# Two edge groups per round, in the column halves of the TensorE array, with the one-hots stationary

## The edit

Two groups make a round, in 52 rounds. Group 0 of a round goes to columns 0 to 63 of the array, group 1 to columns 64 to 127, in turns. The one-hot is now stationary (64 columns) and a gathered row of all 256 features moves, so that the sum comes out as nodes by features. ScalarE copies it to `agg_rows`, TensorE turns it with two transposes (`settle`, laid behind the next round or before a `z` that needs it), and VectorE adds the two windows. The ring has 2 rounds instead of 4 groups, and is freed by rounds. The groups for `z` of a chunk are rounded up to whole rounds (47, 76, 93 become 48, 76, 94). In `table` one float buffer goes: the one-hot of tiles is made in bf16 in the list's own buffer and multiplied in place.

```diff
 W = 64
-RING = 4
+PAIR = 2
+NR = NG // PAIR
+RT = PAIR * G
+RING = 2
...
-READY = tuple(NG * t // NT + 2 for t in FIRST[1:NCH])
+READY = tuple(-(-(NG * t // NT + 2) // PAIR) * PAIR for t in FIRST[1:NCH])
...
-        onehot = sb("onehot", [LANES, 2 * G, W])
+        onehot = sb("onehot", [LANES, 2 * RT, W])
+        agg_rows = sb("agg_rows", [P, 2, D])
...
+        def rounds(items, settled):
+
+            out = []
+            for item in items:
+                if item[0] == "group":
+                    n, half = divmod(item[1], PAIR)
+                    if half + 1 < PAIR:
+                        continue
+                    out.append(("round", n))
+                    if n - 1 > settled:
+                        out.append(("settle", n - 1))
+                        settled = n - 1
+                    continue
+                if item[0] == "z" and settled < READY[item[1]] // PAIR - 1:
+                    settled = READY[item[1]] // PAIR - 1
+                    out.append(("settle", settled))
+                out.append(item)
+            return out
+
+        R0 = G0 // PAIR
+        PREFIX = rounds(PREFIX, -1)
+        EARLY = rounds(EARLY, R0 - 2) + [("settle", NR - 1)]
+        turns = (NR - RING - R0) // RING
+        LATE += [("rounds", R0, 0, turns)]
+        for n in range(R0 + RING * turns, NR):
+            LATE += [("round", n), ("settle", n - 1)]
+        LATE += [("settle", NR - 1), ("residual",)]
...
                 if k >= RING:
-                    pool.wait_ge(group_psum, num(q, k) - RING + 1)
+                    pool.wait_ge(group_psum, round_no(q, k) - RING + 1)
...
-                for j in range(G):
-                    pool.indirect_dma_start(out=msg[:, r * G + j, :], out_offset=None, in_=xn_rows,
+                        return idxr[:, r * RT + j:r * RT + j + 1]
+                for j in range(RT):
+                    pool.indirect_dma_start(out=msg[:, r * RT + j, :], out_offset=None, in_=xn_rows,
                                             in_offset=bass.IndirectOffsetOnAxis(ap=at(j), axis=0)
                                             ).then_inc(msg_in[r], 16)
 
-            def group(q, k):
-                if not isinstance(q, int) or k + RING < NG:
+            def round_(q, k):
+                if not isinstance(q, int) or k + RING < NR:
                     gather(q, k + RING)
...
+            def round_(q, k):
+                n = round_no(q, k)
+                act.wait_ge(group_psum, n + 1)
+                wait_from(act, turned_psum, n - 1)
+                act.activation(agg_rows[:, k % 2, :], bank[6 + k % 2][:, 0:D], ACT.Copy).then_inc(agg_rows_ready, 1)
...
-                g = num(q, k)
-                for j in range(G):
-                    ins = dve.tensor_scalar(onehot[:, k % 2 * G + j, :], iotaP[0:LANES, 0:W], rel_flat[:, bass.ds(g * G + j, 1)],
-                                            wt[:, bass.ds(g * G + j, 1)], ALU.is_equal, ALU.mult)
+                t = round_no(q, k) * RT
+                for j in range(RT):
+                    ins = dve.tensor_scalar(onehot[:, k % 2 * RT + j, :], iotaP[0:LANES, 0:W], rel_flat[:, bass.ds(t + j, 1)],
+                                            wt[:, bass.ds(t + j, 1)], ALU.is_equal, ALU.mult)
                 ins.then_inc(onehot_ready, 1)
 
-            def group(q, k):
-                g = num(q, k)
+            def round_(q, k):
+                dve.wait_ge(group_psum, round_no(q, k) + 1)
+                if not isinstance(q, int) or k + 2 < NR:
+                    onehots(q, k + 2)
+
+            def settle(q, k):
+                n = round_no(q, k)
                 if k == 0:
                     dve.wait_ge(xnT_ready, len(PAIRS))
-                dve.wait_ge(group_psum, g + 1)
-                if not isinstance(q, int) or k + 2 < NG:
-                    onehots(q, k + 2)
-                base = dve.value_load(basei[0:1, bass.ds(g, 1)], min_val=0, max_val=N - 1)
-                wait_from(dve, group_added, g)
-                window = aggT[:, :, bass.ds(base, W)]
-                dve.tensor_tensor(window, window, bank[6 + k % 2][:, :].rearrange("p (c n) -> p c n", c=KC)[:, :, 0:W],
-                                  ALU.add).then_inc(group_added, 1)
+                bases = [dve.value_load(basei[0:1, bass.ds(n * PAIR + h, 1)], min_val=0, max_val=N - 1) for h in range(PAIR)]
+                turned = bank[6 + k % 2][:, D:2 * D].rearrange("p (c h n) -> p c h n", c=KC, h=PAIR)
+                dve.wait_ge(turned_psum, n + 1)
+                for h in range(PAIR):
+                    wait_from(dve, group_added, n * PAIR + h)
+                    window = aggT[:, :, bass.ds(bases[h], W)]
+                    dve.tensor_tensor(window, window, turned[:, :, h, :], ALU.add).then_inc(group_added, 1)
...
-                    hot, val = tile_hot_all[:, 0:2 * n, 0:M], tile_val_all[:, 0:2 * n, :, 0:M]
+                    val = tile_val_all[:, 0:2 * n, :, 0:M]
+                    hot = val[:, :, 0, :]
                     if b > b0:
                         dve.wait_ge(list_psum, b)
                     dve.tensor_tensor(lane_hot_all[:, 0:2 * n, :], iotaP[0:TP, :].unsqueeze(1).broadcast_to([TP, 2 * n, P]),
                                       lanef_all[:, 0:2 * n].unsqueeze(2).broadcast_to([TP, 2 * n, P]), ALU.is_equal)
                     link(dve.tensor_tensor(hot, iotaM[0:TP, tl].unsqueeze(1).broadcast_to([TP, 2 * n, M]),
                                            tilef_all[:, 0:2 * n].unsqueeze(2).broadcast_to([TP, 2 * n, M]), ALU.is_equal))
-                    dve.tensor_scalar(val[:, :, 0, :], hot, lane_id[0:TP, :], None, ALU.mult)
                     for s in range(2):
                         ins = dve.tensor_tensor(val[:, s * n:(s + 1) * n, 1, :], hot[:, s * n:(s + 1) * n, :],
                                                 slot_id[0:TP, s, t0:t0 + n].unsqueeze(2).broadcast_to([TP, n, M]), ALU.mult)
-                    ins.then_inc(hot_ready, 1)
+                    link(ins)
+                    dve.tensor_scalar(hot, hot, lane_id[0:TP, :], None, ALU.mult).then_inc(hot_ready, 1)
...
-            def group(q, k):
-
-                g, r, b = num(q, k), k % RING, k % 2
-                pe.wait_ge(msg_in[r], (q + k // RING + 1) * (16 * G))
-                wait_from(pe, group_added, g - 1)
-                pe.wait_ge(onehot_ready, g + 1)
+            def round_(q, k):
+
+                n, r, b = round_no(q, k), k % RING, k % 2
+                pe.wait_ge(msg_in[r], (q + k // RING + 1) * (16 * RT))
+                wait_from(pe, group_added, (n - 1) * PAIR)
+                pe.wait_ge(onehot_ready, n + 1)
+                for j in range(G):
+                    for h in range(PAIR):
+                        ins = pe.matmul(bank[6 + b][h * W:(h + 1) * W, 0:D], onehot[:, b * RT + h * G + j, :], msg[:, r * RT + h * G + j, :],
+                                        start=(j == 0), stop=(j == G - 1))
+                ins.then_inc(group_psum, 1)
+
+            def settle(q, k):
+                pe.wait_ge(agg_rows_ready, round_no(q, k) + 1)
                 for c in range(KC):
-                    for j in range(G):
-                        ins = pe.matmul(bank[6 + b][:, c * 256:c * 256 + W], msg[:, r * G + j, c * P:(c + 1) * P],
-                                        onehot[:, b * G + j, :], start=(j == 0), stop=(j == G - 1))
-                ins.then_inc(group_psum, 1)
+                    ins = pe.transpose(bank[6 + k % 2][:, D + c * P:D + (c + 1) * P], agg_rows[:, k % 2, c * P:(c + 1) * P], ident[:])
+                ins.then_inc(turned_psum, 1)
```

More of the change, by code:

```diff
@@ L101, in build @@
         aggT = sb("aggT", [P, KC, N + W])
-        ring = sb("ring", [P, RING * G * D])
+        ring = sb("ring", [P, RING * RT * D])
         msg = ring[0:LANES, :].rearrange("p (s d) -> p s d", d=D)
@@ L133, in build @@
         flagi = sb("flagi", [1, 2], I32)
-        idxr = sb("idxr", [LANES, RING * G], I32)
+        idxr = sb("idxr", [LANES, RING * RT], I32)
         relq = sb("relq", [LANES, G])
@@ L181, in build @@
         lanef_all = sb("lanef", [TP, 2 * BT])
-        tile_hot_all = sb("tile_hot", [TP, 2 * BT, max(MT)])
         tile_val_all = sb("tile_val", [TP, 2 * BT, 2, max(MT)], BF16)
@@ L250, in build @@
         group_psum = sem("group_psum")
+        agg_rows_ready = sem("agg_rows_ready")
+        turned_psum = sem("turned_psum")
         group_added = sem("group_added")
@@ L287, in build @@
         y_stored = [sem(f"y_stored{s}") for s in range(2)]
-        yback_in = [sem(f"yback_in{s}") for s in range(RING * G // 2)]
+        yback_in = [sem(f"yback_in{s}") for s in range(RING * RT // 2)]
         res_ready = sem("res_ready")
@@ L335, in build @@
         MIX_LOADS, GNN_LOADS, FFN_LOADS = 9, 3, 6
-        FR = RING * G // 2
+        FR = RING * RT // 2
         PREFIX = []
@@ L425, in build @@
                 EARLY.insert(EARLY.index(("group", g)) + 1, mixrows.pop(0))
-        turns = (NG - RING - G0) // S4
```

(54 more changed lines are left out.)

## What the kernel has to compute

```python
xn = layernorm(x)
msgs = edge_weight[:, None] * xn[src]
agg = segment_sum(msgs, dst, num_segments=N)          # dst is sorted
h = relu(((1 + eps) * xn + agg) @ w1 + b1)
x = x + h @ w2 + b2 + mix(xn)                         # mix: q @ (k.T v / N), heads of 32
u = layernorm(x) * gamma + beta
top2 of u @ Wr + br, weights w = softmax(top2)
x = x + sum over the 2 experts e of w_e * (gelu(u @ W1[e] + b1[e]) @ W2[e] + b2[e])
```

## Where the time went without the edit

| | before |
|---|---|
| median of 3 runs | 930.71 us |
| profiled execution | 925.49 us, span 923.7 us |
| mean granted TensorE clock | 0.825 of full speed |
| TensorE busy with matmuls | 725.4 us (79%) |
| GpSimd busy | 519.4 us (56%) |
| VectorE busy | 354.8 us (38%) |
| ScalarE busy | 169.7 us (18%) |

### One profiled run, no edit

How to read it: one execution, slowest core, us unless ns; L and a number is a source line. 1 busy time by engine, 2 the same in 40 slices (tenths; PEclk the granted TensorE clock), 3 DMA queues, 4 the chain that set the end, 5 groups by cost and what they waited for, 6 DMA issues and landing times. The chain is left out here.

```text
span 923.7 us, 14291 instructions
## 1 busy us (share of the span) xinstructions
PE 725.4 (79%) x4138; PEld 633.7 (69%) x4139; DVE 354.8 (38%) x1322; ACT 169.7 (18%) x439; POOL 519.4 (56%) x568
## 2 busy tenths in 40 slices
PE   2499999888867869579999999679999789925870
PEld 1255777776766668578889788668988678825750
DVE  6411316333322245623333345533336522452542
ACT  3810100000000111011121124111224112631210
POOL 1273677777777534477776734477655534504732
PEclk9999867777775975569999997779999869975895
DMA  8551238333333222456676714466654556516862
GB/s 224 167 155 50 84 107 284 107 104 107 105 105 107 86 79 82 145 156 192 218 218 204 226 46 143 127 211 198 218 167 133 145 163 194 153 48 192 246 176 86
DMA packets 69106, 137.57 MB, mean 149 GB/s; under 512 B 13652, under 2 KB 32400, under 8 KB 68888
## 3 DMA queue, kind: packets, MB, share of 16 engines
q0 software_dynamic: 26112, 71.34, 26.7%
q1 hardware_dynamic: 31528, 54.90, 19.3%
q10 hardware_dynamic: 11376, 10.23, 3.3%
HBM read 116.60 MB, written 19.82 MB: 148 GB/s over the span
## 5 line engine op out<-in xcount | busy, mean ns | idle before, releaser
L643 POOL DMA_INDIRECT ring<-xn_rows,srct x416 | 394.6, 949 | 280.4 <-issue 126.6
L1292 PEld LDWEIGHTS bank<-onehot,ring 128*128 128x128 f32 x1664 | 257.4, 241 | 54.3 <-DMA ring<-xn_rows,srct 40.7
L1292 PE MATMUL bank<-onehot,ring 128*128 128x64 f32 x1664 | 261.0, 325 | 37.1 <-DMA ring<-xn_rows,srct 31.9
L931 DVE TENSOR_SCALAR onehot<-iotaP,rel,wt 128x64 f32<-128x64 f32 x416 | 106.0, 331 | 253.7 <-PE bank L1292 253.3
L1444 PE MATMUL bank<-w2e,hT 128*128 x528 | 138.4, 409 | 13.5 <-issue 9.9
L822 ACT ACTIVATE hT<-bank,b1T 128x128 f32<-128x128 f32 x312 | 89.0, 367 | 323.0 <-PE bank L1431 281.0
L1431 PE MATMUL bank<-xfTe,shared 128*128 128x128 f32 x1056 | 144.1, 294 | 3.0 <-DVE xfTe L1131 2.7
L1431 PEld LDWEIGHTS bank<-xfTe,shared 128*128 128x128 f32 x1056 | 138.1, 209 | 6.3 <-DVE xfTe L1131 3.9
L1444 PEld LDWEIGHTS bank<-w2e,hT 128*128 128x128 f32 x528 | 101.9, 203 | 31.6 <-issue 18.7
L674 POOL DMA_INDIRECT ue<-u_rows,tok_all x78 | 73.9, 948 | 42.0 <-issue 20.4
L1131 DVE TENSOR_SCALAR xfTe<-bank,gammaT,betaT 128x128 f32<-128x128 f32 x156 | 56.8, 405 | 104.7 <-PE bank L1418 104.7
(11 more groups left out here) (175 smaller groups left out, 461.8 us busy)
## 6 DMA issues: line engine op xcount, KB each, us to landing
shared<-in_W SPq DMA_DIRECT2D x66, 512.0 KB, 4.4
y_rows<-ye ACTq DMA_DIRECT2D x78, 128.0 KB
ring<-xn_rows,srct POOLq DMA_INDIRECT x416
w2e<-in_W SPq DMA_DIRECT2D x1, 4096.0 KB, 18.1
out<-xres SPq DMA_DIRECT2D x25, 112.0 KB
ue<-u_rows,tok_all POOLq DMA_INDIRECT x78, 3.4
b2e<-in_b SPq DMA_DIRECT2D x1, 1024.0 KB, 5.9
ring<-y_rows,backi POOLq DMA_INDIRECT x50, 3.1
```

The costliest lines, as they stand in the source:

```text
L643: pool.indirect_dma_start(out=msg[:, r * G + j, :], out_offset=None, in_=xn_rows, in_offset=bass.IndirectOffsetOnAxis(ap=at(j), axis=0)).t ...
L931: ins = dve.tensor_scalar(onehot[:, k % 2 * G + j, :], iotaP[0:LANES, 0:W], rel_flat[:, bass.ds(g * G + j, 1)], wt[:, bass.ds(g * G + j, 1 ...
L1292: ins = pe.matmul(bank[6 + b][:, c * 256:c * 256 + W], msg[:, r * G + j, c * P:(c + 1) * P], onehot[:, b * G + j, :], start=(j == 0), stop ...
```

## Expected

GpSimd's gathers were taken to set the pace through the first 250 us and to cap most later gains; 17 us gained less 12 us of waits made it 5 us faster, 926 us, range 905 to 952.

## Timing with the edit

Run time went up by 4.2%.

| | before | after |
|---|---|---|
| median | 930.7 us (925.6 to 936.7) | 970.35 us (969.49 to 970.71, 4 runs) |
| ratio to before, 95% interval | | 1.0422 (1.036 to 1.0485) |
| span of the profiled execution | 923.7 us | 968.9 us |
| mean granted TensorE clock | 0.825 | 0.826 |
| TensorE busy with matmuls | 725.4 us | 635.6 us |

First the page after, its costliest groups; in the earlier trace rows are two of them before, over a stretch.

A forecast was written before the change was run, and what follows sets the result against it.

The forecast's parts named there:

- gathers through GpSimd bound the first 250 us: Edge stage, first 250 us: GpSimd sets the pace at 1.23 us a gather; all 416 gathers stay, so nothing gained.
- the column halves probably overlap: TensorE's edge rounds: overlap, about two in three, costs 2.0 and 0.4 us a round against 3.8 us for two groups.
- the first layer of chunk 0 comes 7 us later: First routing waits for one group more, 5 us of gathers, and for the turned sum, 2 us.
- blocks of eight gathers and longer blocks of one-hots cost 5 us together: Ring freed in blocks of eight gathers, VectorE's one-hots in blocks of twice the length: estimated cost 5 us.
- a gain of 17 us: Stretches after 390 us: 5 us (390 to 530), 3 us (600 to 660), 9 us (660 to 740 and the like).
- The route named for a slower end: Halves do not overlap: 14 us over 24 rounds, with 12 us of waits 26 us, less hidden: about 950 us.

## Looking back

### Why the prediction was wrong

The main cause of the slowdown is GpSimd's order. The change makes it issue the eight gathers of a round in one block, of 8 x 1.25 us = 10 us, and the gathers that fetch the tokens of the expert tiles stand behind it. TensorE then runs out of tokens (50.8 us of waiting between the first expert tile and the first layer of chunk 2, against 8.7 us before); it reaches the next round late, and GpSimd, which may refill the ring only after that round, waits for it (87.1 us against 45.4 us). The number that shows it: with nothing but the gathers issued by four again, the changed kernel took 928.6 us instead of 970.4 us. The old kernel with nothing but its gathers in blocks of eight took 983.7 us instead of 930.0 us. In both pairs the profiled span moves with the time that GpSimd's ring gathers wait for the edge matmuls: 166.3 us of waiting in a span of 968.9 us against 124.8 us in 925.7 us, and 171.1 us in 983.3 us against 118.2 us in 923.7 us.

Point by point:

- Said: gathers through GpSimd bound the first 250 us, and nothing is gained there. Right. TensorE's matmul time from 60 us to the first layer fell from 206 to 152 us, and the first layer came later, not sooner.
- Said: the column halves probably overlap, and a round costs about 2.0 us and 0.4 us. Right. At full clock the 16 records of a round took 1.95 us, where eight records of the same 256 columns that use the whole array took 1.89 to 1.99 us, and the two transposes that turn the sum took 0.44 us. All in all the edge matmuls fell from 261.0 to 147.8 us busy. The Trainium skill, TensorEngine Tiling (Array Packing), section Key Properties, says that different tiles of the array can load weights and multiply in parallel; the trace agrees.
- Said: the first layer of chunk 0 comes 7 us later, 5 us for one more group and 2 us for the turn. Nearly right in size: 9 us. The second part is misnamed: without copy and turn the layer starts at 308.1 us instead of 308.2 us. Ahead of it stand VectorE's eight one-hots of the next round but one, and the additions.
- Said: blocks of eight gathers and longer blocks of one-hots cost 5 us together. This is the step that failed: the term was of the right kind and far too small. It was an estimate without a row behind it, and it measured 42 us (970.4 less 928.6) for the gathers' blocks alone. The prediction saw GpSimd nearly full (135 of 140 us) and counted only that this caps the gain. It did not follow what a block of 10 us does to the engine behind it: a tile needs its tokens, which are fetched three tiles ahead, and tiles take 3.7 us each where no round stands between them. Three of them are 11 us, by this estimate less than the block and the 4.2 us from the issue of the first token gather to the use of its tokens.
- Said: a gain of 17 us, less 7 us at the first layer. Also too large: with gathers by four all of the change but the block is in place, and it gained 1.4 us where this sum gives 10 us, within the noise (ratio 0.9982, 0.9935 to 1.003). In its profile the first layer starts 8.4 us later than in the kernel before (307.6 against 299.2 us), and from there to the end it takes 6.4 us less (618.1 against 624.5 us) instead of 17 us. GpSimd's pace is what holds the gain back: with half of the ring gathers left out of both kernels, the one with column halves took 790.6 us and the old one 824.5 us, so that the faster matmuls are worth 34 us in the whole kernel once gathers do not set the pace.
- The route named for a slower end, that the halves do not overlap, is not what happened. The kernel is slower than even the 950 us it gave, for the other reason.
- The clock is no cause of its own: its mean is 0.825 and 0.826. Inside the waits it adds, as eight records soon after a stand of 5.42 us took 3.78 us instead of 1.99 us, at a granted clock of 0.50, the lower of the two levels (1.2 instead of 2.4 GHz). In the stretch of groups and expert tiles the granted clock is 0.87 (before 0.92, with gathers by four 0.91), and TensorE's matmuls there take 232.5 us against 224.6 us with gathers by four. So some 8 us of what the blocks cost are slower matmuls behind the waits.

What stays open: what the rounds themselves cost on TensorE and VectorE. With the old matmuls and blocks of eight the kernel took 1040.4 us by rounds and 983.7 us by groups; with gathers by four no run measured it, and it may hide part of the gain of the column halves. Open is also how the 42 us divide between late tokens and the ring refilled late, as no run changed the one without the other; and whether the issues of the gathers or their transfers set the pace, which is read only from rows in which GpSimd issues them back to back, 1.25 us apart.

### What to carry to other kernels

When one engine issues the transfers for two streams of work, the length of its blocks is a latency for the other stream: compare the block (count times the time of one issue) and the landing behind it with how far ahead the other stream is fetched. A change of grain for the sake of one engine can keep the old grain on the others, as here, where the matmuls go by rounds and the gathers by groups. And a faster TensorE gains little in a stage whose gathers already fill the issuing engine; count that engine's issues in the stage first.

### What the runs showed of the hardware

- Two fp32 streams of 256 columns, with stationaries of 64 columns in the two column halves, ran in the time of one: 16 records in 1.95 us, against 8 records in 1.89 to 1.99 us over the whole array, at full clock in both cases. The weight loads of the edge stage fell from 257.4 us (1664 of 128x128) to 74.1 us (832 of 128x64). A round of the changed kernel, at a granted clock of 1.00:

```profile
469.00 1.89 PE L1499 MATMUL bank<-w2e,hT 128*128 x8
470.82 1.95 PE L1341 MATMUL bank<-ring,onehot 128*64 128x256 f32 x16
472.70 0.44 PE L1348 MATMUL bank<-ident,agg_rows 128*128 128x128 f32 x2
```

- Going into this round and out of it, the weight load does not run ahead as it does in the kernel before. The changed kernel, and then the kernel before at the same place of a tile:

```profile
468.89 1.60 PEld L1499 LDWEIGHTS bank<-w2e,hT 128*128 128x128 f32 x8
470.82 1.49 PEld L1341 LDWEIGHTS bank<-ring,onehot 128*64 128x64 f32 x16 [0.33 <-issue]
472.70 0.20 PEld L1348 LDWEIGHTS bank<-ident,agg_rows 128*128 128x128 f32 x2 [0.39 <-issue]
```

```profile
445.15 1.59 PEld L1444 LDWEIGHTS bank<-w2e,hT 128*128 128x128 f32 x8 [0.75 <-issue]
446.77 1.97 PEld L1292 LDWEIGHTS bank<-onehot,ring 128*128 128x128 f32 x16
```

  The gaps of 0.33 and 0.39 us are those at full clock; at the lower level they are 0.65 and 0.76 us. In the kernel before the edge weights follow the second layer's after 0.03 us. The Trainium skill, TensorEngine Tiling (Array Packing), section Key Properties, says that a change of tiling mode drains TensorE. The gaps fit that; no run here tested it.
- A gather by GpSimd of 128 rows of 1 KB took 0.95 us and 0.30 us of issue in every kernel (medians): back to back they follow each other every 1.25 us.
